# ScalarE copies out of PSUM and score order in the first attention, order of tile heights in the expert stages, and row length in the first score pass

**Trace summary.** One profiled execution on the slowest core, in us unless ns is written; L12 is line 12 of the kernel. 1 busy time (PEld: TensorE's weight loads), 2 busy tenths in 40 slices (PEclk: granted clock), 3 DMA queues, 4 the chain that ended last, 5 costly groups with the idle time before them and its releaser, 6 DMA issues. The chain is left out here.

```text
span 1540.4 us, 29260 instructions
## 1 busy us (share of the span) xinstructions
PE 1172.0 (76%) x10071; PEld 874.0 (57%) x10102; DVE 844.9 (55%) x2029; ACT 613.4 (40%) x1294; POOL 286.2 (19%) x321
## 2 busy tenths in 40 slices
PE   6599999773999999938733266666562699999997
PEld 5566666572555655536523145554452567778886
DVE  3656766557111232328889799999787611222222
ACT  0133333250222222214355388888485522123332
POOL 0111111003444444210000000000000082024443
PEclk9899999755999999969855555555595599989999
DMA  3230000017111121010011100000000351111110
GB/s 95 109 103 1 0 0 0 2 55 287 30 35 27 47 84 40 13 33 27 4 42 45 36 21 16 19 16 13 1 1 1 144 203 35 33 41 51 53 38 1
DMA packets 51522, 69.35 MB, mean 45 GB/s; under 512 B 11270, under 2 KB 44951, under 8 KB 48692
## 3 DMA queue, kind: packets, MB, share of 16 engines
q1 hardware_dynamic: 37946, 52.56, 10.1%
q0 software_dynamic: 12928, 15.03, 3.8%
q10 hardware_dynamic: 576, 0.82, 0.2%
HBM read 41.93 MB, written 23.28 MB: 42 GB/s over the span
## 5 line engine op out<-in xcount | busy, mean ns | idle before, releaser
L964 DVE TENSOR_TENSOR m_hid<-m_p_a,m_silu 128x448 f32<-128x448 f32 x64 | 40.0, 625 | 213.1 <-ACT m_silu L944 213.1
L1440 PE MATMUL q_p_r<-q_more,q_x_b 128*128 128x512 bf16 x64 | 35.6, 557 | 75.5 <-ACT q_o_all L1411 56.2
L906 PE MATMUL m_p_y<-m_mix,m_hid 128*112 128x192 f32 x512 | 86.8, 328 | 8.0 <-issue 7.5
L2059 ACT ACTIVATE r_hid<-rb_p_h,r_own 128x128 f32<-128x128 f32 x192 | 53.1, 376 | 91.6 <-PE rb_p_h L2034 91.6
L906 PEld LDWEIGHTS m_p_y<-m_mix,m_hid 128*112 128x112 f32 x512 | 82.3, 177 | 11.4 <-issue 11.4
L856 POOL DMA_INDIRECT m_xin<-normal_rows,m_take x64 | 66.1, 1032 | 120.9 <-PE m_p_x L897 79.6
L944 ACT ACTIVATE m_silu<-m_p_g 128x448 f32<-128x448 f32 x64 | 34.9, 545 | 130.5 <-PE m_p_g L920 130.5
L865 POOL DMA_INDIRECT expert_rows<-m_y,m_put x64 | 61.7, 964 | 74.5 <-ACT m_y L938 59.5
L1738 PE MATMUL q_p_s<-q_i_qk 128*128 128x1 bf16 x64 | 12.3, 192 | 82.9 <-DVE q_i_qk L1320 62.4
L2041 PE MATMUL rb_p_y<-r_mix,r_hid 128*128 x384 | 72.3, 339 | 0.0
L2077 DVE TENSOR_TENSOR r_biased<-rb_p_y,r_b_down 128x192 f32<-128x192 f32 x32 | 11.4, 357 | 106.9 <-PE rb_p_y L2041 106.9
(11 more groups left out here) (416 smaller groups left out, 3085.2 us busy)
## 6 DMA issues: line engine op xcount, KB each, us to landing
r_mix<-in_mix SPq DMA_DIRECT2D x9, 1155.0 KB
m_mix<-in_mix SPq DMA_DIRECT2D x8, 1152.0 KB, 15.6
expert_rows<-a_zero SPq DMA_DIRECT2D x4, 1024.0 KB
q_y_qk<-q_i_qk SPq DMA_DIRECT2D x32, 120.0 KB, 2.0
q_i_qk<-q_y_qk SPq DMA_DIRECT2D x32, 120.0 KB, 2.0
routed_in<-a_blank SPq DMA_DIRECT2D x1, 3104.0 KB
r_xin<-routed_in SPq DMA_DIRECT2D x32, 97.0 KB, 1.9
normal_rows<-m_xn_all SPq DMA_DIRECT2D x8, 279.0 KB
```

What stands on the lines that cost most here:

```text
L906: last = nc.tensor.matmul(p_y[0:TILE, t // 2, t % 2 * D:t % 2 * D + D], hid[:, (j - 1) % 2, f, t * TILE:t * TILE + TILE], down[:, (j - 1) ...
L964: nc.vector.tensor_tensor(hid[:, j % 2, f], p_a[:, f % 2, 0:SLOT], silu[:, f % 2], ALU.mult)\
L1440: last = nc.tensor.matmul(p_r[:, lo:hi], x_b[:], qq[:, lo:hi], start=False, stop=True)
L2059: nc.scalar.activation(hid[:, (j - 1) % 2, k], p_h[:, (j - 1) % 2, k % 2, k // 2 * BLK:k // 2 * BLK + BLK], ACT.Gelu, bias=own[:, (j - 1) ...
```

**Starting point.**

- time, median of 3: 1540.78 us (1539.19 to 1541.07)
- the profiled execution's own time: 1542.21 us
- span of its profile: 1540.4 us
- TensorE busy: 1172.0 us (76%)
- VectorE busy: 844.9 us (55%)
- ScalarE busy: 613.4 us (40%)
- TensorE's wait in the first attention (value products) for VectorE's residual addition: 14.9 us, 30 times
- TensorE's wait in the first score pass for VectorE's conversion: 62.4 us, 31 times
- first attention, 115 to 308 us: TensorE busy: 172.8 us of 193
- first expert stage, 385 to 655 us: TensorE busy: 262.0 us of 270
- shared and routed experts, 1232 to 1540 us: TensorE busy: 294.4 us of 308

**Reference program.**

```python
h = _L0_tok_ref(x, L0_tok_W)
h = jnp.concatenate([h, _L0_txt_ref(x_txt, ...)], axis=1)
h = h + _L0_attn_ref(_layernorm(h, axis=-1), ...)   # random features, causal
h = h + _L0_ffn_ref(_layernorm(h, axis=-1), ...)    # top 2 of 8 experts, SiLU gate
h = h + _L1_attn_ref(_layernorm(h, axis=-1), ...)   # 8-bit integers, logarithmic softmax
h = h + _L1_ffn_ref(_layernorm(h, axis=-1), ...)    # expert 0 for all, one of 8 more, GELU

# _L0_attn_ref, the core
a = jnp.einsum('lbhdf,lbhf->lbhd', jnp.cumsum(kf[..., None, :] * vl[..., :, None], axis=0), qf)
denom = jnp.einsum('lbhf,lbhf->lbh', qf, jnp.cumsum(kf, axis=0))[..., None]
out = jnp.einsum('ble,eo->blo', a / (denom + EPS), w_out[0]) + b_out

# _L1_attn_ref, the part of the first score pass
y, _ = fq_act(x @ fq_weight(w_qkv).T + b_qkv)       # rounded to 8-bit steps
attn = jnp.einsum('bhnd,bhmd->bhnm', q, k) * attn_scale
attn, s_attn = fq_act(attn)                         # its step needs the range over all scores
```

**Change tried.** In the first attention all twelve score products of a step stand together at the head of TensorE's work; VectorE masks them ahead of the normalisation of an older sample instead of after it; the projected output is copied by ScalarE into SBUF, the residual addition reads that copy, and the next value products wait for the copy instead of the addition. In the three expert stages the order of 128-row and 64-row matmuls alternates from one hidden tile to the next, so that two groups of the same height follow each other. In the first score pass the rounded queries and keys have rows of 94 elements instead of 93, of which the last is filled once by GpSimd, and VectorE converts all 94.

```diff
--- before.py
+++ after.py
@@ -325,6 +325,7 @@
         att = sb("att", [L, 2, H, HD])
         av = sb("av", [128, H // 4, L])
         att_t = sb("att_t", [KH + 1, 2, 2, L])
+        o = sb("o", [L, 2, D])
         zero, blank = sb("zero", [128, 2048]), sb("blank", [128, D + 2])
         s_zero, s_blank, s_fill = sem("a_zero"), sem("a_blank"), sem("a_fill")
 
@@ -420,6 +421,11 @@
                         act.wait_ge(s_xt, at(base, j + 1))
                         nc.scalar.copy(xn_t[0:KH, j % 2], p_xv[0:KH, 0:2 * L].rearrange("p (t l) -> p t l", t=2))\
                             .then_inc(s_xnt, 1)
+                    if has(4):
+                        m = at(base, j - 4)
+                        wait(act, s_hadd, at(base, j - 5))
+                        act.wait_ge(s_o, m + 1)
+                        nc.scalar.copy(o[:, (j - 4) % 2], p_o).then_inc(s_oc, 1)
                     if has(1):
                         m = at(base, j - 1)
                         wait(act, s_norm, at(base, j - 4))
@@ -440,8 +446,8 @@
                                                    flat[:, 32 * G * t:32 * G * t + 32 * G], g.ident[0:L, 0:L])
                     return last
 
-                def score_products(j, tiles):
-                    for t in tiles:
+                def score_products(j):
+                    for t in range(TI):
                         for q in range(G):
                             last = nc.tensor.matmul(p_a[:, q, t * L:t * L + L],
                                                     feat_t[32 * q:32 * q + 32, (j - 3) % 2, TI + t],
@@ -454,11 +460,11 @@
                     if has(3):
                         te.wait_ge(s_featt, at(base, j - 2))
                         wait(te, s_mask, at(base, j - 3))
-                        score_products(j, range(0, TI // 2))
+                        score_products(j).then_inc(s_a, 1)
                     if has(4):
                         te.wait_ge(s_mask, at(base, j - 3))
                         te.wait_ge(s_vx, at(base, j - 3))
-                        wait(te, s_hadd, at(base, j - 4))
+                        wait(te, s_oc, at(base, j - 4))
                         for h in range(H):
                             t, q = h // 4, h % 4
                             last = nc.tensor.matmul(p_vt[32 * q:32 * q + 32, t * L:t * L + L], vx[:, (j - 4) % 4, h],
@@ -480,8 +486,6 @@
                         for t in range(H // 4):
                             last = nc.tensor.transpose(p_av[:, t * 128:t * 128 + 128], av[:, t], g.ident[:])
                         last.then_inc(s_av, 1)
-                    if has(3):
-                        score_products(j, range(TI // 2, TI)).then_inc(s_a, 1)
                     if has(1):
                         te.wait_ge(s_xnt, at(base, j))
                         for t in range(2):
@@ -528,19 +532,6 @@
                         wait(v, s_xt, at(base, j - 1))
                         nc.vector.tensor_scalar(xn[:, j % 2], one(g.h, n), one2(g.mean, n), one2(g.rs, n),
                                                 ALU.subtract, ALU.mult).then_inc(s_xn, 1)
-                    if has(4):
-                        m = at(base, j - 4)
-                        v.wait_ge(s_av, m + 1)
-                        wait(v, s_at, at(base, j - 5))
-                        o = p_av.rearrange("p (h e) -> p h e", h=H)
-                        wait(v, s_norm, m)
-                        nc.vector.scalar_tensor_tensor(out=den[:, 0], in0=eps[:, (j - 4) % 4], scalar=float(F) ** 0.5,
-                                                       in1=o[:, :, HD], op0=ALU.mult, op1=ALU.add).then_inc(s_den, 1)
-                        v.wait_ge(s_den, m * 2 + 1)
-                        nc.vector.reciprocal(den[:, 1], den[:, 0]).then_inc(s_den, 1)
-                        v.wait_ge(s_den, m * 2 + 2)
-                        nc.vector.tensor_tensor(att[:, (j - 4) % 2], o[:, :, 0:HD],
-                                                den[:, 1].unsqueeze(2).broadcast_to([L, H, HD]), ALU.mult).then_inc(s_norm, 1)
                     if has(3):
                         m = at(base, j - 3)
                         v.wait_ge(s_a, m + 1)
@@ -550,6 +541,19 @@
                                                            p_a[:, q, 0:TI * L].rearrange("p (t l) -> p t l", t=TI),
                                                            mask[:].unsqueeze(1).broadcast_to([L, TI, L]), ALU.mult)
                         last.then_inc(s_mask, 1)
+                    if has(4):
+                        m = at(base, j - 4)
+                        v.wait_ge(s_av, m + 1)
+                        wait(v, s_at, at(base, j - 5))
+                        ov = p_av.rearrange("p (h e) -> p h e", h=H)
+                        wait(v, s_norm, m)
+                        nc.vector.scalar_tensor_tensor(out=den[:, 0], in0=eps[:, (j - 4) % 4], scalar=float(F) ** 0.5,
+                                                       in1=ov[:, :, HD], op0=ALU.mult, op1=ALU.add).then_inc(s_den, 1)
+                        v.wait_ge(s_den, m * 2 + 1)
+                        nc.vector.reciprocal(den[:, 1], den[:, 0]).then_inc(s_den, 1)
+                        v.wait_ge(s_den, m * 2 + 2)
+                        nc.vector.tensor_tensor(att[:, (j - 4) % 2], ov[:, :, 0:HD],
+                                                den[:, 1].unsqueeze(2).broadcast_to([L, H, HD]), ALU.mult).then_inc(s_norm, 1)
                     if has(1):
                         m = at(base, j - 1)
                         v.wait_ge(s_proj, m + 1)
@@ -569,8 +573,8 @@
                             .then_inc(s_arg, 1)
                     if has(4):
                         m = at(base, j - 4)
-                        v.wait_ge(s_o, m + 1)
-                        nc.vector.tensor_tensor(one(g.h, m), one(g.h, m), p_o, ALU.add).then_inc(s_hadd, 1)
+                        v.wait_ge(s_oc, m + 1)
+                        nc.vector.tensor_tensor(one(g.h, m), one(g.h, m), o[:, (j - 4) % 2], ALU.add).then_inc(s_hadd, 1)
                         v.wait_ge(s_hadd, m + 1)
                         nc.vector.bn_stats(one(g.stats, m), one(g.h, m)).then_inc(g.s_mv[1], 1)
                 pipeline(v, B, 4, emit)
@@ -912,13 +916,14 @@
                             te.wait_ge(s_wts[j], 16)
                             for f in range(NF):
                                 wait(te, s_hid, n * NF + (f - 1))
-                                for c, p in enumerate((p_a, p_g)):
-                                    nc.tensor.matmul(p[:, f % 2, 0:SLOT], up[:, j % E, c, f * 128:f * 128 + 128],
-                                                     xt[:, j % 2, c], start=True, stop=False)
-                                for c, p in enumerate((p_a, p_g)):
-                                    rows = slice(64 - 64 * c, 128 - 64 * c)
-                                    last = nc.tensor.matmul(p[:, f % 2, 0:SLOT], up2[rows, j % E, f * 128:f * 128 + 128],
-                                                            xt[rows, j % 2, 1 - c], start=False, stop=True)
+                                for short in (f % 2, 1 - f % 2):
+                                    for c, p in enumerate((p_a, p_g)):
+                                        rows = slice(64 - 64 * c, 128 - 64 * c)
+                                        weights = up2[rows, j % E, f * 128:f * 128 + 128] if short else \
+                                            up[:, j % E, c, f * 128:f * 128 + 128]
+                                        last = nc.tensor.matmul(p[:, f % 2, 0:SLOT], weights,
+                                                                xt[rows, j % 2, 1 - c] if short else xt[:, j % 2, c],
+                                                                start=short == f % 2, stop=short != f % 2)
                                 last.then_inc(s_mm1, 1)
                     pipeline(te, 2 * E, 1, emit, E)
 
@@ -1231,7 +1236,7 @@
 
             for t, k, scale in ((0, 0, even_inv[:, 0:1]), (1, 0, even_inv[:, 1:2]), (2, 1, col("y_inv")),
                                 (3, 2, even_inv[:, 2:3]), (4, 3, even_inv[:, 3:4])):
-                last = nc.scalar.activation(dst[:, :, t], src[:, :, k], ACT.Identity, bias=magic[:, 0:1], scale=scale)
+                last = nc.scalar.activation(dst[:, :, t, 0:L], src[:, :, k], ACT.Identity, bias=magic[:, 0:1], scale=scale)
             last.then_inc(sem_done, 2)
 
         row_max = sb("row_max", [128, B, QB])
@@ -1243,7 +1248,7 @@
         i_v = y_v[:].rearrange("p s d -> p (s d)")[:, 0:B * D // 2].bitcast(BF16).rearrange("p (s d) -> p s d", s=B)
         with ExitStack() as ctx1:
             sb1 = lambda name, shape, dt=F32: ctx1.enter_context(nc.sbuf_tensor("q3_" + name, shape, dt))
-            r_qk, i_qk = sb1("r_qk", [128, 2, 2, IT, L]), sb1("i_qk", [128, 2, IT, 96], BF16)
+            r_qk, i_qk = sb1("r_qk", [128, 2, 2, IT, L + 1]), sb1("i_qk", [128, 2, IT, 96], BF16)
             r_v = sb1("r_v", [L, STEPS, D])
```

(43 more changed lines are left out.)

**Outcome.** The kernel now needs 3.2% less time.

The changed kernel takes 1490.78 us (median of 4, 1486.59 to 1494.93), against 1540.92 us before; the ratio is 0.9681, with a 95% interval of 0.9665 to 0.9696. That is 50 us less, where 33 were forecast.

A forecast was written before the change was run, and what follows sets the result against it. TensorE was taken to bound the first attention and expert stages, VectorE the first score pass. Terms of minus 10, 14 and 9 us sum to minus 33 us: 1508 us, range 1496 to 1522 us.

The forecast's parts named there:

- The attention: First attention: addition wait of 0.5 us a step goes, about 0.15 us returns; net 0.3 us in some 32 steps, minus 10 us.
- a wait of 0.5 us a step for the residual addition: First attention: ScalarE's copy frees the bank earlier, with twelve score products ahead of it, so this 0.5 us a step goes.
- a new one of 0.15 us for the normalised output: First attention: half the score products (0.57 us) leave, so 0.47 us of slack becomes a wait of about 0.15 us.
- The tile heights: Expert stages, TensorE the bound: one change dropped per tile, 64, 16 and 64 tiles; minus 14 us if shorter matmuls pay the same.
- 0.10 us for a change of height: Expert stages: a tall pair takes 0.75 us before tall matmuls, 0.85 before half-height ones, so a change costs 0.10 us.
- The conversion: First score pass, VectorE full: 470 elements take about 0.39 us instead of 687 ns; 32 steps by 0.3 us, minus 9 us.
- rows of even length: First score pass: 768 elements in even-length rows take 606 ns; at that pace 470 elements take about 0.39 us.

**Why the prediction was right on the direction and wrong on the size.**

**The main cause.** The kernel gained 50 us (1540.92 to 1490.78) because TensorE, the bound in the first attention and in the expert stages, changes the height of its tiles less often and no longer waits for the residual addition. In the attention, joining the score products and moving the masks took a step from 6.72 to 5.98 us, and it did so without ScalarE's copy too. In the routed blocks two changes fewer took a block from 5.36 to 4.97 us. Putting a one-column matmul with weights of 128 columns between the two short groups cost 0.22 us a block with 64 rows and 0.51 us with 128, so two changes of height cost 0.29 us there, most of those 0.39. Whether it is part of this that the tall one takes both halves of the array at once was not tested. With weights of 32 columns, another shape either way, both heights cost 0.35 us, so the runs do not tell height from any other change of shape.

**The attention: minus 10 us forecast, minus 23.5 measured.** The forecast was that a wait of 0.5 us a step for the residual addition would go and a new one of 0.15 us for the normalised output would come. Both happened. The value products used to start 1.07 us after their half of the score products on average, where a half without a wait behind it takes 0.51: 0.56 us a step, now gone. And TensorE now uses the normalised output 0.06 us after it is ready, where it lay ready for 0.47 to 0.64 us, and a step has become 0.17 us longer there. The step that failed is a term put at nothing: what joining the score products saves by itself. Two halves of 0.51 us became one group of 0.83; the transposes ahead of the place that the second half left went from 0.42 to 0.33 us and the value projections behind it from 0.73 to 0.65. That is 0.35 us a step, and 0.56 and 0.35 less 0.17 make the measured 0.74. The joined products have 32 rows and stand between matmuls of 93 to 128 rows, so joining drops two changes of height as well; 0.17 us for each fits the price in the expert stages, but no run of the attention separates it from other effects of the order.

The forecast also put the end of the wait on ScalarE's copy. With the copy alone, the score products split as before, a step took 6.24 us, so the copy can take most of the wait away; with the products joined, the masks moved and no copy it took 5.98 us, just as with both. Joined products cover the wait, as the addition then starts 0.21 us after them instead of 0.53 to 0.75. The two are substitutes, and the copy adds nothing in a step here.

**The tile heights: minus 14 us forecast, about minus 28 measured.** The forecast was that a change between 128-row and 64-row matmuls costs time and that the new order drops 64, 16 and 64 of them; the mechanism and the count were right. The step that failed is the term's size, "0.10 us for a change of height". I read only the tall pair ahead of a change (0.85 instead of 0.75 us); the short pair behind it also loses 0.1 us (0.48 instead of 0.37). From the routed blocks a change costs 0.39 / 2 = 0.2 us, and from the shared expert too (a group from 14.59 to 14.19 us with two changes fewer). In the first expert stage the stretch from one set of down projections to the next group of transposes fell from 15.77 to 15.08 us, 0.17 us for each of four changes, and the transposes by another 0.06; 0.14 us came back as longer idle time ahead of the down projections (0.43 to 0.57 us), which start 0.1 us behind the last hidden values in both kernels. So the expert's period fell by 0.61, from 17.19 to 16.58 us. The Trainium skill, TensorEngine Tiling, section Key Properties, says that a change of the tiling mode, not of the tile alone, drains TensorE. By that rule every visit to another tile shape pays at its start and at its end. The traces agree as far as they go: 0.1 us on either side of a change of height, and the same 5.32 us a block for the 64-row and the 128-row matmul when weights of 32 columns made both another shape; that it is a drain they do not show.

**Luck with the clock.** Thirty-two blocks by 0.39 us make 12.5 of the 17.2 us that the routed blocks gave. The rest is the clock. TensorE waited 2.2 and 1.5 us (1.4 in the second case) ahead of the stage, before and after the change alike. In the kernel before, the granted clock then was 0.50 to 0.58 from 1352.5 to 1367.4 us, the lower level (1.2 GHz) for most of it, and twelve down products took 3.77 us instead of 2.22; in the changed kernel it was 0.62 from 1315.5 to 1320 us and 1.00 behind, and the first such twelve took 2.22. The two timelines, before and then after:

```profile
1363.61 3.77 PE L2041 MATMUL rb_p_y<-r_mix,r_hid 128*128 x12
```

```profile
1322.76 2.22 PE L2050 MATMUL rb_p_y<-r_mix,r_hid 128*128 x12
```

The granted clock of the stretch was 0.96 before and 0.99 after. The attention has such a part too. Its full steps, which kept their length throughout, make 20.6 of the 23.5 us (28 steps, each 0.73 to 0.74 shorter on average); the last three steps fell from 19.3 to 16.4 us, at a granted clock of 0.85 before and 0.91 after from 250 us on. In a run with the same attention and a clock of 0.77 there, these three took 19.5 us. That either gain follows from the change was not shown; the changed kernel's own runs lie 8 us apart. Together they are up to 7.6 of the 54.2 us between the two profiles. Without them the kernel would take up to 1496 us (the profiled execution's 1487.96 and 7.6) or 1498 us (the median and 7.6), as an estimate.

**The conversion: minus 9 us forecast, nothing measured.** The step that failed is the inference that rows of even length were what made another conversion fast (768 elements in 606 ns, a pace by which 470 would take 0.37 us, not the 0.39 of the forecast). Rows of 94 instead of 93 elements left VectorE's conversion in the first score pass at 690 ns, after 687. That other conversion had no gaps in its rows on either side, while here the destination keeps a gap of two elements behind each row. With rows of 96 on both sides, no gaps, 480 elements took 456 ns and the pass got 6.9 us shorter, with the kernel at 1481.6 us. VectorE was the bound there, as said; the change did not reach what makes the operation slow. That this is the gap and not the length of 94 is the likelier reading; rows of 94 without a gap on either side were not run. The Trainium skill, VectorE: DVE Perf Modes, section What auto-detection actually checks, says that a single source and a destination in SBUF get two results a cycle if their outermost dimensions that aren't 1 are both even or equal. By that rule 470 elements in one run against five rows of 94 fail, and 480 against 480 pass; the measured 690 and 456 ns agree, though the trace does not show in which dimensions the instructions were encoded.

**The range.** The forecast of faster held, but 1490.78 lies below 1496: the price of a change of height, 0.17 to 0.2 us instead of 0.10, the uncounted 0.35 us a step of the joined score products and some luck with the clock outweigh the 9 us that the conversion did not bring. The estimate without the luck reaches the range's lower end, so the clock may have decided that the time left it.

**What to carry to other kernels.**

Where TensorE is the bound, count the changes of tile shape in its program and put matmuls of one shape together; read the price from the distances between starts on both sides of a change, not on one. When a change does two things to one wait, ask for each alone whether it would do: here moving work did it, and the copy made to do it was not needed. A wait that the profile does not list can be read from the time between an operand being ready and its use: when that is the same few hundredths of a microsecond in every step, the engine waits. For a conversion on VectorE, look at gaps on both sides of the operation, and not only at the length of the rows.

**What was not expected of the hardware.**

A 64-row matmul of one column of data and 32 columns of weights, set between 64-row matmuls with 128, cost 0.35 us a block (4.97 to 5.32), more than one with four times the weights (0.22 us). With 128 rows it was the other way, 0.35 us narrow and 0.51 us wide. And joined 32-row score products took 0.83 us where two separate halves took 0.51 each.
